# Adapters of the first block moved out of their own stage and into the two attentions beside it

## The chip, the cores and the metric

The kernel runs on one core of a Trainium2 chip. The time is the device time of one launch in microseconds (us); each number given for a kernel is the median of its runs. A profiled execution has a time of its own, and a span from its first to its last instruction.

## The reference

Four layers work on x of 4 batches x 512 tokens x 128 channels, with a context of 154 tokens for each batch. All is float32.

```
x = x + attention0(context, latents = norm(x))   # 16 heads of 64; keys and values from context and latents together
x = x + adapters(norm(x))                         # 8 experts of rank 16, the best 2 of each token
x = x + attention1(norm(x), context, mask)        # 16 heads of 8, masked over the context
x = x + ffn(norm(x))                              # 8 experts of width 352, the best 2 of each token
```

The adapters, which the change moves, are for each token:

```
gates = softmax(x @ Wr + br); the two largest, scaled so that they sum to 1
h_e   = gelu(x @ Wd[e] + bd[e])                   # tanh form
out   = sum over the two experts of w_e * (x + h_e @ Wu[e] + bu[e])
```

## The kernel before

Every engine has its own instruction list, written out by hand, and waits on semaphores where it needs another's result. The order in each list is the schedule; there is no planner. The stages are:

**First attention** (lines 532 to 549 on TensorE, 869 to 878 on ScalarE, 1184 to 1201 on VectorE, 1458 to 1464 on GpSimd). A unit is one pair of heads of one batch, 32 units; a step is 128 queries of a unit, 128 steps. In step t TensorE does the scores of t (`scores`, L473), turns the rest of the probabilities of t-2 (`turn_rest`, L494 to L496), does a side round if step t-1 has one (`side_of`), a quarter of the value matmuls of the unit before (`pv`, L512), turns the first eight tiles of the probabilities of t-1 (`turn_four`, L486, twice), and a projection round for a unit to come (`rounds_of`, L415 to L417). VectorE takes the two maxima of t (L1141), takes out the side round (`side_out`), makes low parts (L1121), copies turned probabilities (L1154) and inverts the sums (L1146). ScalarE copies the rest of the transposes of t-2 (`keep_rest`, L861), does the two exponentials of t (L845), copies the first four of t-1 (L854) and a projection's high part. The scores have one set of PSUM banks, so the scores of t+1 wait for the exponentials of t. Side rounds go through PSUM bank T1, which `turn_four` uses too, and TensorE waits in between until VectorE has emptied it. Side rounds are values ("v"), the output projection of the batch before ("wo", 8 matmuls for 128 tokens, at units 1 and 2 of the next batch) and the turning of the next latents ("xt").

**Adapter stage** (lines 551 to 603 on TensorE, 888 to 911 on ScalarE, 1203 to 1272 on VectorE). After the last unit: the output projection of batch 3 (L554), the norm of each batch (`norm_x`: moments L1025, a square root on ScalarE L827, then L1040), turning (L562), router logits (L569), hidden layer (L581) with Gelu (L900), the choice of the two experts on all 16 tiles at once (`top2`, 128x128 elements, L1226 to L1251, each operation waiting for the one before), turning and spreading the weights (L585, L590), up (L596, L597), and a second norm and turning for each batch. The loads for the second attention start when L554 is done (line 364).

**Second attention** (`unit1`, lines 702 to 742 on TensorE, 950 to 971 on ScalarE, 1327 to 1349 on VectorE, `spread` on GpSimd). 16 units, four for each batch, in a software pipeline: in unit u TensorE does the scores and values of u, the maxima of unit u+2 (`max1`, L646, four rounds, each waiting for VectorE's L1301 to take the one before), the projections of unit u+3 (`q1_proj` L612, `kv1_proj` L631) and turns the row maxima (`rows1`, L655). VectorE begins a unit by adding those to the queries (`q1_max`, L1309), and TensorE's next `q1_proj` waits for that since both use one bank. Units -2 and -1 fill the pipeline. At three of four units an extra round (`extra_of`) turns, turns back or projects a batch's result through bank KB.

**FFN** (lines 772 to 811). It is not changed but for the place of its third weight matrix in memory.

ScalarE's functions stand in tables: Exp, Sqrt and Gelu each need another one, and the program has an ACT_TABLE_LOAD ahead of an activation that needs a table which is not there. Copy and Identity need none.

Of the kernel before, what the change touches and what calls it, by code (L numbers as in the profile page):

```python
# [11 lines left out]
ALU = mybir.AluOpType  # L12
# [3 lines left out]
P = 128  # L16
# [90 lines left out]

def side_of(s):

    u, n = divmod(s, QT)  # L110
    b, i = divmod(u, PAIRS)
    if values_of(s)[1] is not None:
        return values_of(s)[1]
    if b > 0 and (i, n) in ((1, 1), (1, 2), (2, 0), (2, 1)):
        return "wo", b - 1, ((1, 1), (1, 2), (2, 0), (2, 1)).index((i, n))
    if b + 1 < B and (i, n) == (3, 0):
        return "xt", b + 1, 0
    return None
# [12 lines left out]
def build(nc, a, out):  # L131
    with ExitStack() as ctx:
# [3 lines left out]
        def sem(name):  # L136
# [52 lines left out]
        lg, gate, g2, eq, hot, wgt = (flat_prob[:, S + i * NT * E:S + (i + 1) * NT * E].rearrange("p (t e) -> p t e", e=E)  # L189
                                      for i in range(6))  # L190
        red = sb("red", [P, NT])
        wsum = sb("wsum", [P, NT])

# [3 lines left out]
        def carve(*shape):  # L197
# [18 lines left out]
        probm = carve(2, G1, S)  # L216
        probt = carve(2, S)
# [12 lines left out]
        assert used["n"] <= 2 * (2 * KT + 2) * S  # L230
# [14 lines left out]
        we2 = flat_v0[:, 11 * D + 4 * F:11 * D + 4 * F + 2 * NF * D].rearrange("p (a j d) -> p a j d", a=2, j=NF)  # L245
# [5 lines left out]
        wT = flat_big[0:E, 0:TOK]  # L251
# [3 lines left out]
        hidden = flat_big[:, TOK:2 * TOK]  # L255
        used["n"] = 0
# [13 lines left out]
            wo_last x1_done ln_ready xt_done xnT_done logits_done logit_ready gate_exp hT_done h_gelu  # L270
            wT_tr wT_done wb_done hw_done up_done x2_done second_loaded b_slots_done ctx1_ready
# [21 lines left out]
        for step in range(STEPS):  # L293
            for r, numbers, name in ((rounds_of(step), pr_no, "v_act"), (side_of(step), side_no, "v_dve")):
                if r is not None:
                    numbers[r] = len(numbers)
                    if r[0] == "v":
                        v_taken[name] += 1
                        v_no[r] = (name, v_taken[name])
        pr_order, side_order = list(pr_no), list(side_no)  # L300

        def wait_taken(eng, kind, w, c):

            name, n = {"q": ("q_lo", w + 1), "k": ("k_lo", 2 * w + c + 1), "v": v_no.get((kind, w, c)),
                       "wo": ("wo_added", QT * w + c + 1), "xt": ("kvf_ready", w + 1)}[kind]
# [7 lines left out]
        QB, KB, OB = 4, 5, 6  # L313
# [6 lines left out]
        def _(sp):  # L320
# [43 lines left out]
            sp.wait_ge(s["wo_last"], QT)  # L364
            for dst, src in ((wq1, a["Wq_slots"]), (wk1, a["Wk_slots"]), (own_group, a["tail_consts"])):
                sp.dma_start(dst, src).then_inc(s["second_loaded"], 16)
            for h in range(GH):
# [5 lines left out]
                             ).then_inc(s["second_loaded"], 16)  # L373
            load_expert(0, 0, "expert_even")
# [15 lines left out]
        def _(pe):  # L390
# [49 lines left out]
            def side(kind, w, c):  # L440
# [76 lines left out]
            pe.wait_ge(s["first_params"], 16 * N_FIRST)  # L517
            pe.wait_ge(s["lat_ready"], 1)
            for t in range(QT):
                last = tr(ps[:, T0, t * P:(t + 1) * P], xn[:, t, :], ident)  # L520
            last.then_inc(s["xt0_done"], 1)
            context_transposes(0, T1)
            projection("q", 0, 0)
            projection("k", 0, 0)
            projection("k", 0, 1)
            pe.wait_ge(s["lat_ready"], 2)
            for b in range(1, B):
                context_transposes(b, b - 1)
            pe.wait_ge(s["kvf_ready"], 1)
            pe.wait_ge(s["ct_taken"], B)  # L530

            for t in range(STEPS + QT + 1):
                if t < STEPS:
                    scores(t)
                if 2 <= t < STEPS + 2:
                    turn_rest(t - 2)
                if 1 <= t <= STEPS and side_of(t - 1) is not None:
                    if t > 1:
                        pe.wait_ge(s["ev1"], t - 1)
                    side(*side_of(t - 1))  # L540
                if t > QT:
                    pv((t - 1) // QT - 1, (t - 1) % QT)
                if 1 <= t <= STEPS:
                    turn_four(t - 1, 0)
# [1032 lines left out]
```

## Time and profile before

| | us |
|---|---|
| median of 3 runs | 1153.85 (1153.25 to 1153.9) |
| the profiled execution | 1153.61 |
| its span | 1151.8 |
| TensorE busy | 1068.4 (93%) |
| VectorE busy | 665.9 (58%) |
| ScalarE busy | 588.1 (51%) |
| GpSimd busy | 177.8 (15%) |

The mean granted clock of TensorE is 0.966 of its full 2.4 GHz. The profile has matmuls (PE) and weight loads (PEld) as two rows, of one engine. A float32 matmul appears as two instructions. Busy times of matmuls overlap at their ends, so the start of the next instruction is what tells a matmul's cost.

### The profile page before, as it was taken

How to read it: one execution, taken by the hardware profiler on the slowest of the kernel's cores; microseconds unless marked ns; L12 is line 12 of the kernel's file. 1: busy time of each engine (PE TensorE's matmuls, PEld its weight loads, DVE VectorE, ACT ScalarE, POOL GpSimd, SP SyncE). 2: the span in 40 equal slices, each digit the busy share in tenths (PEclk: the TensorE clock that was granted, in tenths of full speed). 3: DMA queues.
4: the chain of work that ended last, by engine and by line, in shares of the span. 5: the costliest groups of instructions: out<-in, count | busy, mean ns of one | idle time of the engine just before them, and what ended most of it. 6: DMA issues, size and time to landing. Idle time of an engine off the chain costs nothing.

```text
span 1151.8 us, 18380 instructions
## 1 busy us (share of the span) xinstructions
PE 1068.4 (93%) x6720; PEld 727.6 (63%) x6720; DVE 665.9 (58%) x1413; ACT 588.1 (51%) x1186; POOL 177.8 (15%) x515
## 2 busy tenths in 40 slices
PE   1899999999999999999999998968887699999998
PEld 1566666666666666666766655644444478888887
DVE  5666666656656566666556647556665565444443
ACT  0466666656666656666566643046665432222222
POOL 4321211112111112111111100024222000000000
PEclk9999999999999999999999997579999799999999
DMA  6000000000000000000000002000000000000001
GB/s 151 1 1 1 1 1 1 2 1 1 1 1 1 1 1 1 1 1 2 1 1 1 1 1 63 1 0 1 1 1 1 1 1 20 19 19 19 19 20 37
DMA packets 22752, 11.49 MB, mean 10 GB/s; under 512 B 7841, under 2 KB 22289, under 8 KB 22673
## 3 DMA queue, kind: packets, MB, share of 16 engines
q1 hardware_dynamic: 19553, 8.86, 3.0%
q10 hardware_dynamic: 3120, 1.57, 0.5%
q8 instruction: 50, 0.82, 0.3%
q14 instruction: 29, 0.24, 0.1%
HBM read 9.38 MB, written 1.05 MB: 9 GB/s over the span
## 4 chain that ended last, share of the span: by engine, by line
PE 86%; DVE 7%; ACT 4%; issue 2%; DMA 1%; POOL 0%; SPq 0%; DVEq 0%; ACTq 0%
PE ps L512 16%; PE ps L473 12%; PE ps L486 11%; PE ps L788 7%; PE ps L494 4%; PE ps L780 4%; PE ps L782 4%; PE ps L781 4%; PE ps L415 2%; PE ps L416 2%; PE ps L417 2%; PE ps L452 2%; PE ps L612 2%; ACT pT L917 2%; PE ps L675 1%
## 5 line engine op out<-in xcount | busy, mean ns | idle before, releaser
L1141 DVE TENSOR_REDUCE nmax<-ps 128x1 f32<-128x666 f32 x256 | 206.0, 846 | 94.6 <-PE ps L473 94.6
L845 ACT ACTIVATE prob<-ps,nmax 128x666 f32<-128x666 f32 x256 | 207.4, 820 | 11.5 <-DVE nmax L1141 11.5
L512 PE MATMUL ps<-pT,v 128*64 128x512 f32 x768 | 192.4, 609 | 0.7 <-DVE big L1160 0.7
L486 PEld LDWEIGHTS ps<-consts,prob 128*128 128x128 f32 x1024 | 110.0, 141 | 107.9 <-ACT prob L845 67.3
L1154 DVE COPY pT<-ps 128x512 f32<-128x512 f32 x128 | 88.6, 692 | 149.3 <-PE ps L486 149.3
L473 PE MATMUL ps<-qk 64*128 64x334 f32 x1536 | 155.6, 334 | 1.2 <-issue 0.8
L861 ACT COPY pT<-ps 128x512 f32<-128x512 f32 x128 | 75.0, 586 | 154.9 <-PE ps L496 154.9
L486 PE MATMUL ps<-consts,prob 128*128 128x128 f32 x1024 | 141.0, 280 | 4.8 <-DVE v L1128 4.6
L473 PEld LDWEIGHTS ps<-qk 64*128 64x128 f32 x1536 | 119.6, 189 | 36.3 <-issue 26.8
L1447 POOL COPY prob_tail<-prob 128x26 f32<-128x26 f32 x256 | 53.1, 207 | 401.0 <-ACT prob L845 401.0
L1005 ACT ACTIVATE pT<-ps 128x512 f32<-128x512 f32 x64 | 38.3, 598 | 132.3 <-PE ps L782 125.9
L1382 DVE TENSOR_TENSOR pT<-pT,ps 128x512 f32<-128x512 f32 (+1 forms) x96 | 65.7, 686 | 55.0 <-PE ps L782 36.4
L854 ACT COPY pT<-ps 128x512 f32<-128x512 f32 x128 | 75.3, 589 | 38.5 <-PE ps L486 36.4
L788 PEld LDWEIGHTS ps<-v,pT 128*128 128x128 f32 (+1 forms) x768 | 90.6, 191 | 4.1 <-DVE pT L1382 1.2
L788 PE MATMUL ps<-v,pT 128*128 128x128 f32 (+1 forms) x768 | 91.0, 274 | 0.8 <-DVE pT L1382 0.8
L512 PEld LDWEIGHTS ps<-pT,v 128*64 128x64 f32 x768 | 44.4, 135 | 63.8 <-issue 62.4
L780 PE MATMUL ps<-ws,qk 128*128 128x512 f32 (+1 forms) x192 | 79.8, 415 | 2.1 <-DVE pT L1382 1.7
L782 PE MATMUL ps<-ws,qk 128*128 128x512 f32 (+1 forms) x192 | 76.1, 396 | 0.0
L781 PE MATMUL ps<-ws,qk 128*128 128x512 f32 (+1 forms) x192 | 76.0, 396 | 0.0
L1301 DVE TENSOR_REDUCE nmax<-ps 128x4 bf16<-128x616 f32 x64 | 51.4, 803 | 35.5 <-PE ps L646 35.5
L1398 DVE SCALAR_TENSOR_TENSOR big<-ps,wcol,big 128x128 f32<-128x128 f32 x128 | 36.0, 344 | 60.1 <-PE ps L788 47.0
L932 ACT ACTIVATE pT<-ps,mcol 128x512 f32<-128x512 f32 x64 | 48.7, 780 | 37.2 <-PE ps L665 37.2
(199 smaller groups left out, 1550.8 us busy)
## 6 DMA issues: line engine op xcount, KB each, us to landing
v<-in_L_ffn_w_dram SPq DMA_DIRECT2D x8, 176.0 KB, 2.3
v<-in_L_ffn_v_dram SPq DMA_DIRECT2D x8, 176.0 KB, 2.3
big<-in_L_xattn_Wkv_dram ACTq DMA_DIRECT2D x2, 512.0 KB, 9.7
v<-in_L_ffn_w_dram SPq DMA_DIRECT2D x16, 64.0 KB, 2.3
out_dram<-big SPq DMA_DIRECT2D x4, 256.0 KB, 2.3
x<-in_x_dram SPq DMA_DIRECT2D x1, 768.0 KB, 10.1
big<-in_L_xattn_Wq_dram ACTq DMA_DIRECT2D x1, 512.0 KB, 5.8
wo<-in_L_xattn_Wo_dram SPq DMA_DIRECT2D x1, 512.0 KB
```

Of the source, the lines that this page charges most:

```text
L473: last = mm(ps[:, 2 * h + c, 0:KC], qs[r, u % 2, q], ks[r, u % 2, c * KO:c * KO + KC], start=(i == 0), stop=(i == 2))
L486: last = tr(ps[:, T0 + h, k * P:(k + 1) * P], prob[:, t % 3, h, k * P:(k + 1) * P], ident)
L512: last = mm(ps[DH0 * h:DH0 * h + DH0, PVB, :], v0[:, u // VP % 2, k, P * (u % VP) + DH0 * h:P * (u % VP) + DH0 * h + DH0], pT[:, u % 2, i, ...
L780: mm(o, w[:, 0, :], high, start=True, stop=False)
L781: mm(o, w[:, 0, :], low, start=False, stop=False)
L782: mm(o, w[:, 1, :], high, start=False, stop=True).then_inc(s[done], 1)
L788: last = mm(ps[:, 6 + i % 2, t * P:(t + 1) * P], hid[0:fn, i % 2, j, t * P:(t + 1) * P], we2[0:fn, (i // B) % 2, j, :], start=(j == 0), st ...
L845: af(prob[:, t % 3, h, :].rearrange("p (c k) -> p c k", c=2), scores_view(h), ACT.Exp, bias=nmax[:, t % 3, h:h + 1], accum_out=den[:, t % ...
L854: cp(pT[:, u % 2, 0:QT, n * P:(n + 1) * P], ps[:, T0, :].rearrange("p (k q) -> p k q", k=QT)).then_inc(s["ev0"], 1)
L861: cp(pT[:, u % 2, 2 * QT:2 * KT + 2, n * P:(n + 1) * P], ps[:, T0, :].rearrange("p (k q) -> p k q", k=4)).then_inc(s["ev2"], 1)
L1141: rd(nmax[:, t % 3, h:h + 1], scores_view(h), AX.XY, ALU.max, negate=True).then_inc(s["m_done"], 1)
L1154: tc(pT[:, u % 2, QT:2 * QT, n * P:(n + 1) * P], ps[:, T1, :].rearrange("p (k q) -> p k q", k=QT)).then_inc(s["ev1"], 1)
```

## The change

- The adapters of batches 0 to 2 become side rounds of the first attention, seven for each batch: "xa" (turn norm(x)), "lo" (logits), "hd" (hidden), "wt" (turn the weights), "wb" (spread them over the experts' rows), "up", "xb" (turn the norm of the new x). A table, ADAPTER_STEPS, says which step has which; all go through bank T1. VectorE does the norms and the choice of experts in pieces at the ends of steps (`adapters_between`), ScalarE has a square root after steps 77, 108 and 121, and a Gelu at the end of steps 83, 95 and 113.
- The output projection of batch 3 stands in unit -2 of the second attention, behind the first maximum matmul; the adapters of batch 3 are spread over its units -1 to 8 in the same seven rounds, through bank KB (which is T1 now). The second norm of batch 3 is done by unit 8, and its tokens are needed first by the projection of unit 12.
- The first projections of the second attention (`q1_proj(0)`, `kv1_proj(0)`) stand ahead of the last value matmuls of the first one. The weights of the second attention load when unit 27 of the first has its values.
- The adapters' routing works on 128x32 elements, a batch at a time. All four batches' adapters do the same arithmetic as before.
- GpSimd multiplies the values' tails after the keys and not before, clears vm and vt when unit 30 has its values, and adds the output bias to batches 0 to 2 and, later, to batch 3.
- The banks of the second attention are QB 7, KB 5 and OB 4 and 6 (before 4, 5, and 6 and 7); its buffers move within the same memory.

```diff
+ADAPTER_STEPS = {80: ("xa", 0), 81: ("lo", 0), 82: ("hd", 0), 88: ("wt", 0), 89: ("wb", 0), 90: ("up", 0),
+                 92: ("xa", 1), 93: ("lo", 1), 94: ("hd", 1), 100: ("wt", 1), 106: ("wb", 1), 108: ("up", 1),
+                 109: ("xa", 2), 110: ("lo", 2), 112: ("hd", 2), 117: ("wt", 2), 118: ("wb", 2), 119: ("up", 2),
+                 122: ("xb", 0), 123: ("xb", 1), 124: ("xb", 2)}
+ADAPTER_EARLY = {0: "lo", 3: "wt", 4: "wb", 5: "up", 8: "xb"}
+ADAPTER_LATE = {-1: "xa", 0: "hd"}
...
# TensorE: a round
+            def adapter_round(kind, c):
+                if kind in ("xa", "xb"):
+                    pe.wait_ge(s["ln1_ready" if kind == "xa" else "ln2_ready"], c + 1)
+                    for t in range(QT):
+                        last = tr(ps[:, T1, t * P:(t + 1) * P], xn[:, QT * c + t, :], ident)
+                elif kind == "lo":
+                    pe.wait_ge(s["xa_done"], c + 1)
+                    for t in range(QT):
+                        last = mm(ps[:, T1, t * E:(t + 1) * E], turned_x[:, t * P:(t + 1) * P], wr0[:], start=True, stop=True)
+                elif kind == "hd":
+                    last = mm(ps[:, T1, :], wd[:].rearrange("p e r -> p (e r)"), turned_x, start=True, stop=True)
+                elif kind == "wt":
+                    pe.wait_ge(s["aw_done"], c + 1)
+                    for t in range(QT):
+                        last = tr(ps[0:E, T1, t * P:(t + 1) * P], adapter_wgt[:, t, :], ident)
+                elif kind == "wb":
+                    pe.wait_ge(s["wT_done"], c + 1)
+                    last = mm(ps[:, T1, :], expert_of_row, wT, start=True, stop=True)
+                else:
+                    pe.wait_ge(s["hw_done"], c + 1)
+                    for t in range(QT):
+                        o = ps[:, T1, t * P:(t + 1) * P]
+                        mm(o, hidden[:, t * P:(t + 1) * P], wu[:], start=True, stop=False)
+                        last = mm(o, wT[:, t * P:(t + 1) * P], bu[:], start=False, stop=True)
+                return last
...
# TensorE, first attention
+                if t == STEPS + 1:
+                    pe.wait_ge(s["second_loaded"], 16 * LOADS1)
+                    q1_proj(0)
+                    pe.wait_ge(s["ev1"], STEPS)
+                    kv1_proj(0)
                 if t > QT:
                     pv((t - 1) // QT - 1, (t - 1) % QT)
...
# TensorE, unit1
                 if ahead:
                     max1(z, 0)
+                if u == -2:
+                    pe.wait_ge(s["o_done"], UNITS0)
+                    for t in range(QT):
+                        for j in range(PAIRS):
+                            last = mm(ps[:, OB[0], t * P:(t + 1) * P], big[:, (UNITS0 - PAIRS + j) % RING, t * P:(t + 1) * P],
+                                      wo0[:, j, :], start=(j == 0), stop=(j == PAIRS - 1))
+                    last.then_inc(s["wo_last"], 1)
+                if u in ADAPTER_EARLY:
+                    kb_free(ADAPTER_EARLY[u], B - 1, 0)
+                    adapter_round(ADAPTER_EARLY[u], B - 1).then_inc(s["side_done"], 1)
                 if next_one:
                     q1_proj(y)
...
+                if u in ADAPTER_LATE:
+                    kb_free(ADAPTER_LATE[u], B - 1, 0)
+                    adapter_round(ADAPTER_LATE[u], B - 1).then_inc(s["side_done"], 1)
...
# ScalarE, at the end of step t
+                if t in (77, 108, 121):
+                    roots(*{77: (0, 2 * QT), 108: (2 * QT, 3 * QT), 121: (0, 3 * QT)}[t])
+                if ADAPTER_STEPS.get(t - 1, ("", 0))[0] == "lo":
+                    adapter_gates(ADAPTER_STEPS[t - 1][1])
+                if ADAPTER_STEPS.get(t - 1, ("", 0))[0] == "hd":
+                    adapter_gelu(ADAPTER_STEPS[t - 1][1])
...
# ScalarE, at the end of unit u
+                if u in (-2, 6):
+                    roots(NT - QT, NT)
+                if u == 0:
+                    adapter_gates(B - 1)
+                    adapter_gelu(B - 1)
...
# VectorE, at the end of step t
+            def adapters_between(t):
+                if t in (75, 76, 107):
+                    c = {75: 0, 76: 1, 107: 2}[t]
+                    dve.wait_ge(s["wo_added"], QT * (c + 1))
+                    ln_moments(c, {75: None, 76: (0, 2 * QT), 107: (2 * QT, 3 * QT)}[t])
+                if t in (78, 109):
+                    inverse(*{78: (0, 2 * QT), 109: (2 * QT, 3 * QT)}[t])
+                if t in (78, 79, 109):
+                    ln_apply({78: 0, 79: 1, 109: 2}[t], "ln1_ready")
+                for c, first in enumerate((83, 95, 112)):
+                    if first <= t < first + 6:
+                        adapter_weights(c, t - first + 1)
+                if t in (92, 111, 120):
+                    c = {92: 0, 111: 1, 120: 2}[t]
+                    dve.wait_ge(s["x2_done"], c + 1)
+                    ln_moments(c, {92: None, 111: None, 120: (0, 3 * QT)}[t])
+                if t == 122:
+                    inverse(0, 3 * QT)
+                if t in (122, 123, 124):
+                    ln_apply(t - 122, "ln2_ready")
...
# VectorE, in unit1
                 if z < UNITS1:
                     take_max1(z, 3)
+                if u == -1:
+                    inverse(NT - QT, NT)
+                    ln_apply(B - 1, "ln1_ready")
+                if u in ADAPTER_LATE:
+                    side_out(ADAPTER_LATE[u], B - 1, 0)
+                if u in (1, 2):
+                    for part in range(3 * u - 2, 3 * u + 1):
+                        adapter_weights(B - 1, part)
+                if u == -2:
+                    dve.wait_ge(s["wo_last"], 1)
+                    xb = x[:, NT - QT:NT, :]
+                    tt(xb, xb, ps[:, OB[0], :].rearrange("p (t d) -> p t d", t=QT), ALU.add).then_inc(s["x1_done"], 1)
+                    dve.wait_ge(s["x1_done"], 1)
+                    ln_moments(B - 1, (NT - QT, NT))
+                if u == 5:
+                    dve.wait_ge(s["x2_done"], B)
+                    ln_moments(B - 1, (NT - QT, NT))
+                if u == 7:
+                    inverse(NT - QT, NT)
+                    ln_apply(B - 1, "ln2_ready")
```

`adapter_weights` is the routing of before in six parts of three to five operations, on 128x32 elements.

## Rows read from the trace of the kernel before

**Rows 1.** Windows: us, busy (instructions) of each engine, granted clock, DMA share, GB/s.

```profile
core 0: us, PE busy (x) PEld busy (x) DVE busy (x) ACT busy (x) POOL busy (x), PEclk, DMA share, GB/s
448.00:676.00 228.00, 228.00 (x1601) 145.07 (x1600) 138.37 (x243) 146.39 (x319) 33.02 (x139) 1.00 0.00 1
...
701.00:755.00 54.00, 46.89 (x143) 29.93 (x143) 31.09 (x116) 15.07 (x26) 5.45 (x15) 0.62 0.09 22
755.00:770.00 15.00, 11.29 (x36) 6.55 (x36) 9.00 (x13) 6.10 (x11) 3.51 (x6) 0.64 0.00 0
770.00:899.00 129.00, 105.75 (x539) 59.09 (x537) 77.00 (x141) 84.17 (x142) 34.49 (x41) 0.98 0.00 1
```

**Rows 2.** Timeline at the hand-over: start, us, engine, line, operation [idle before <-releaser].

```profile
681.87 5.37 PE L512 MATMUL ps<-pT,v 128*64 128x512 f32 x24 [0.58 <-DVE big L1160]
688.02 7.41 PE L554 MATMUL ps<-wo,big 128*128 128x128 f32 x64 [0.78 <-DVE big L1160]
...
728.84 1.84 POOL L1494 MEMSET pT<- 128x1024 f32 x2 [50.21 <-DVE x L1269]
...
755.02 0.52 PE L646 MATMUL ps<-ws 128*128 128x308 f32 x2 [4.05 <-POOL k_tails L1488]
```

**Rows 3.** Timeline of weight loads: the first ones of the scores of six steps.

```profile
206.16 0.91 PEld L473 LDWEIGHTS ps<-qk 64*128 64x128 f32 x12 [0.20 <-issue]
210.35 0.77 PEld L473 LDWEIGHTS ps<-qk 64*128 64x128 f32 x10 [0.20 <-ACT prob L845]
...
224.43 0.91 PEld L473 LDWEIGHTS ps<-qk 64*128 64x128 f32 x12 [0.20 <-issue]
230.41 0.77 PEld L473 LDWEIGHTS ps<-qk 64*128 64x128 f32 x10 [0.20 <-issue]
...
668.76 0.91 PEld L473 LDWEIGHTS ps<-qk 64*128 64x128 f32 x12 [0.17 <-issue]
672.49 0.62 PEld L473 LDWEIGHTS ps<-qk 64*128 64x128 f32 x5 [0.17 <-issue]
```

**Rows 4.** Timeline of TensorE: transposes and logits at full clock.

```profile
695.27 1.04 PE L562 MATMUL ps<-consts,xn 128*128 128x128 f32 x8
...
699.25 1.95 PE L569 MATMUL ps<-wr,big 128*128 128x8 f32 x16
```

**Rows 5.** Timeline of ScalarE and VectorE where steps of the first attention begin.

```profile
463.73 0.59 ACT L861 COPY pT<-ps 128x512 f32<-128x512 f32 x1 [1.55 <-PE ps L496]
...
522.04 0.59 ACT L861 COPY pT<-ps 128x512 f32<-128x512 f32 x1 [1.12 <-PE ps L496]
...
652.57 1.61 DVE L1141 TENSOR_REDUCE nmax<-ps 128x1 f32<-128x666 f32 x2 [0.81 <-PE ps L473]
653.15 0.59 ACT L861 COPY pT<-ps 128x512 f32<-128x512 f32 x1 [1.27 <-PE ps L496]
653.64 0.82 ACT L845 ACTIVATE prob<-ps,nmax 128x666 f32<-128x666 f32 x1
```

**Rows 6.** Timeline of ScalarE: a table load, the square root behind it, and Gelu.

```profile
689.52 1.28 ACT L827 ACT_TABLE_LOAD   x1 [7.61 <-DVE mv L1046]
690.81 0.22 ACT L827 ACTIVATE sd<-mv 128x16 f32<-128x16 f32 x1
...
709.51 0.69 ACT L900 ACTIVATE pT<-ps,cols 128x512 f32<-128x512 f32 x1
```

**Rows 7.** Timeline of VectorE: moments, normalising, one routing operation.

```profile
687.96 0.86 DVE L1025 BATCH_NORM_STATS2 stats<-x 128x6 f32<-128x128 f32 x4
...
691.28 1.11 DVE L1040 TENSOR_SCALAR xn<-x,mv,rstd 128x128 f32<-128x128 f32 x4
...
708.23 0.29 DVE L1232 TENSOR_REDUCE red<-prob 128x16 f32<-128x128 f32 x1 [0.38 <-ACT prob L886]
```

**Rows 8.** Timeline of a unit of the second attention: two starts of q1_max, and ScalarE's longest wait.

```profile
796.32 0.69 DVE L1309 TENSOR_TENSOR ws<-ws,ps 128x512 fp32r<-128x512 f32 x1 [0.23 <-PE ps L655]
798.45 0.78 ACT L932 ACTIVATE pT<-ps,mcol 128x512 f32<-128x512 f32 x1 [2.67 <-PE ps L665]
...
804.33 0.69 DVE L1309 TENSOR_TENSOR ws<-ws,ps 128x512 fp32r<-128x512 f32 x1 [0.51 <-PE ps L655]
```

More of the change, by code:

```diff
@@ L529, in _ @@
[L529 to L544, printed above, removed]
-                    if side_of(t - 1) is not None:
-                        wait_taken(pe, *side_of(t - 1))
-                    turn_four(t - 1, 1)
-                if t < STEPS and rounds_of(t) is not None:
-                    projection(*rounds_of(t))
@@ new lines, in _ @@
+            pe.wait_ge(s["lat_ready"], 1)
+            for t in range(QT):
+                last = tr(ps[:, T0, t * P:(t + 1) * P], xn[:, t, :], ident)
+            last.then_inc(s["xt0_done"], 1)
+            context_transposes(0, T1)
+            projection("q", 0, 0)
+            projection("k", 0, 0)
+            projection("k", 0, 1)
+            pe.wait_ge(s["lat_ready"], 2)
+            for b in range(1, B):
+                context_transposes(b, b - 1)
+            pe.wait_ge(s["kvf_ready"], 1)
@@ new lines, in transpose_xn, with router @@
+            def transpose_xn(c):
+                pe.wait_ge(s["ln_ready"], c + 1)
+                for t in range(QT):
+                    last = nc.tensor.transpose(ps[:, 4 + c, t * P:(t + 1) * P], xn[:, QT * c + t, :], ident)
+                last.then_inc(s["xt_done"], 1)
+            def router(c, w, copies):
+                pe.wait_ge(s["xnT_done"], copies)
+                for t in range(QT * c, QT * c + QT):
+                    last = mm(ps[:, 1, t * E:(t + 1) * E], xnT[:, t * P:(t + 1) * P], w[:], start=True, stop=True)
+                if c == B - 1:
+                    last.then_inc(s["logits_done"], 1)
@@ new lines, in _ @@
+            dve.wait_ge(s["ct_done"], 1)
+            context_out(0, T1)
+            dve.wait_ge(s["x_rest"], 16)
+            first_stats(1, 2, 3)
+            tc(identb[:], ident)
+            tc(neg_place[:], consts[0:1, C_PLACE:C_PLACE + P])
+            inverse(LN, B * LN)
+            first_apply([tile for b in range(1, B) for tile in sources(b)[QT:LN]])
+            low("q", 0, 0)
+            low("k", 0, 0)
+            low("k", 0, 1)
+            for b in range(1, B):
+                dve.wait_ge(s["ct_done"], b + 1)
+                context_out(b, b - 1)
```

517 lines of the change are left out of this document (250 added, 267 removed).

## The prediction, on record before the result

> **What bounds the kernel now.** I read the stages by windows first, then the timeline where one stage hands over to the next, then the lengths of single steps. In the first attention TensorE is busy for all of the 228.0 us looked at while VectorE and ScalarE have 39% and 36% free [rows 1]: what is added there on TensorE is paid in full, what is added on the others is free until it touches the chain below. Between the last value matmul and the first matmul of the second attention's maxima lies the adapter stage, from 687.2 (681.87 + 5.37) to 755.02 us: 67.8 us, most of it at a granted clock of 0.62, in which the engines wait for each other in turn [rows 1, 2]. The second attention has TensorE busy for 105.8 of 129.0 us; it is a loop of waits between TensorE, VectorE and ScalarE rather than one full engine [rows 1].
>
> A step of the first attention starts with its score matmuls. A light step takes 4.19 us (206.16 to 210.35), one with eight 128x128 matmuls of a side round 5.98 (224.43 to 230.41), one near the end with nothing to fill it 3.73 (668.76 to 672.49) [rows 3]. So a side round is paid in full (1.79), and 3.73 is the floor that the chain scores, maximum, exponential, next scores sets. The other step lengths that I use come from the same rows of other steps: 4.43, 4.60, 5.06, 5.13 and 5.29.
>
> **The change, part by part.**
>
> *Removed:* the 67.8 us.
>
> *Adapters of batches 0 to 2, TensorE.* At full clock a 128x128 float32 matmul takes 0.22 (7.41 / 32), also with 8 columns (1.95 / 8 is 0.24, less its last one's tail); a transpose 0.11 (8 in 1.04, less the tail); a pass of 512 columns 0.45 (5.37 for 24 passes, two side by side), so a 512-column matmul 0.90 [rows 2, 4]. A batch: turning x 0.44, logits 0.89, hidden 0.90, turning weights 0.44, spreading them 0.90, up 1.79, turning the new x 0.44: 5.80. Three batches: +17.4.
>
> *Their ScalarE work.* Sqrt three times (after steps 77, 108, 121) and Gelu three times (after 83, 95, 113) stand between Exps, so each brings two table loads of 1.28 [rows 6]. The first load and the function run in ScalarE's idle time before it keeps the rest of the transposes, 1.55 or 1.27 us (1.12 where a copy of the values comes before) [rows 5]; the Exp load comes right ahead of the exponential, which starts 0.49 after that copy, and is paid by the chain. The step after has a floor of 3.73 + 1.28 + (1.28 + function − idle), the function 0.22 for Sqrt and 0.69 for Gelu, and 0.05 for handing over. Step 78: 5.29 against 4.19, +1.1. Step 84: 5.48 against 4.43, +1.05. Step 96: 5.91 against 5.13, +0.8. Step 109: 5.4 against 6.8, as it has the up round: nothing. Step 114: 5.76 against 4.19, +1.55. Step 122: 5.3 against 4.19, +1.1. Together +5.6. From below this is 0 (loads hidden), from above six times 2.57 + 0.7, some 20.
>
> In the Trainium skill, "ScalarE: Activation LUTs", section "What ACT_TABLE_LOAD costs", a switch is given as 1.28 us of load and 1.38 of drain. The trace has the load at 689.52 and the Sqrt at 690.81, 1.29 later: no drain is seen there [rows 6]. By the page these steps would cost some 15 us more in sum; the row decides.
>
> *Their VectorE work.* Moments and variance of four tiles take 1.56 (687.96 to the load that waits for them at 689.52), normalising four 1.11 plus 0.2; a routing step on 128x32 some 0.22, an estimate between the 0.29 of 128x128 and nothing [rows 6, 7]. They stand ahead of the next maximum, where VectorE idles 0.81 (0.35 to 1.05 in other steps) and the maximum may come 0.2 late without moving the exponential [rows 5]. The largest overflow (1.56 − 0.45 − 0.2, 0.9) falls into steps of 5 us, well over floor + 0.9. Only near step 124 does it show: +0.5. Bounds: 0 and, if the overflow of all some 25 pieces were paid, 8.
>
> *Hand-over.* q1 and kv1 of unit 0 now go ahead of the last 24 passes: 0.90 + 0.75 less the 0.58 that TensorE idled there [rows 2], +1.0. kv1 waits for GpSimd's zeroing (1.84 for two fills [rows 2]), which starts as unit 30's values end, some 2.7 before; I take it as just in time. The loads of the second attention's weights move to unit 27's end, some 50 us ahead: nothing.
>
> *Last output projection (32 matmuls, 7.2) and batch 3 in the second attention.* Before, the projection lay beside the norms; now it stands in unit −2 behind the first maximum. That unit took 7.1 (755.0 to 762.1) and now takes 13.2: 0.6, wait, 7.2, q1 0.9, then three rounds of matmul, maximum 0.8 and slot copies, rows 0.4: +6.1. Behind it VectorE adds x (0.7) and takes moments (1.56) before q1_max, less 0.6 idle: +1.7. Unit −1: normalising 1.3 and turning 0.44 ahead of rows, less what a full clock gives back there: +1.5. A unit is 8.0 (796.32 to 804.33), and VectorE idles only 0.23 to 0.51 before q1_max, which TensorE's q1 waits for [rows 8]: what VectorE does at a unit's end is paid less 0.4, what TensorE does early in a unit lies beside q1_max (0.7). Unit 0: logits 0.3, hidden 0.4, and Gelu: it can only start about 4.6 after the unit's last exponential would have let the next begin; against ScalarE's idle of 2.67 that costs 1.5; 2.2 in all. Units 1 and 2: eleven routing operations each, 2.4 − 0.4: 2.0 each. Unit 3: weights 0.7. Unit 4: 0.4. Unit 5: up 1.1 and moments 1.1. Unit 6: two loads and Sqrt, 2.8 against 2.67: 0.2. Unit 7: 0.9. Unit 8: 0. Units 0 to 8: +10.6. Bounds for the whole of batch 3 (19.9): below, only the projection and half the rest, 13; above, the rest doubled, 34.
>
> *Sum:* −67.8 + 17.4 + 5.6 + 0.5 + 1.0 + 6.1 + 1.7 + 1.5 + 10.6 = −23.4. The profiled execution took 1153.61 (span 1151.8), 0.2 below the median of 1153.85: 1130.2. The FFN is as before.
>
> **The rivals.**
> *Inserts cheaper:* the loops absorb them, table loads included. For it: no insert's cost is seen in the trace before. Against: the idle times are smaller than most inserts. 1130 − 5.6 − 7: 1118.
> *Inserts dearer:* table loads cost their full 2.57 each pair in the first attention (+10), or batch 3's pieces stall a second engine each (+8). For it: ScalarE's order puts the Exp load on the chain. 1138 to 1148.
> *Slower than before, by the clock:* batch 3's waits make TensorE sparse enough to be throttled in units 0 to 8. The granted clock was 0.64 on average in 755 to 770 (TensorE busy 75%), and 0.98 in 770 to 899 (82%) [rows 1]. A unit has some 7 us of TensorE work; at half clock that is 14, +5 a unit; from five such units on the gain is gone, with nine it is 1175. Against: the inserts add as much matmul work as waiting. The Trainium skill ("TensorE: Matmul & The Clock Gate", "What's actually happening") has the throttled clock as the default that only activity lifts, which is the rule that speaks for this rival; the low clock of the adapter stage agrees.
> *The change merely moves the stage:* if batch 0 to 2 waited for something late, the gap would stay. Against: x of batch 2 is complete at step 106, some 100 us before the end.
>
> **How the numbers follow.** Forecast 0.62; cheaper 0.12; dearer 0.18; clock 0.05; merely moved 0.03. Same means within 0.2% (2.3 us), about what a measurement tells apart. Slower 0.06, same 0.02, faster 0.92. The range, 1118 to 1145, takes in the cheaper case and most of the dearer one; the bounds of the unknown costs (−5.6 − 7, +10 + 8) are a little wider at the top.
>
> **What would show it.** First attention: the last maximum some 23.5 later than 674.7; step 84 at 5.5, step 114 at 5.8, steps 91 and 109 at 7.1 and 6.8; table loads 1.28 long with an idle TensorE behind. Between the last value matmul and the first 128x308 matmul under 1 us. Unit −2 near 15 us, units 1 and 2 near 10. It is wrong if the first attention grows by less than 15 or more than 32, or if the clock stays at half beyond unit 1.

## The result, and the profile after

| | before | after |
|---|---|---|
| median of the runs, us | 1153.55 | 1143.69 |
| lowest to highest | 1153.04 to 1153.9 | 1143.49 to 1148.16 |
| profiled execution (span) | 1153.61 (1151.8) | 1148.16 (1146.0) |
| mean granted clock | 0.966 | 0.973 |

The ratio is 0.9924, 95% interval 0.9905 to 0.9942. The kernel is faster by 9.9 us where 23.4 were forecast. The profiled execution of after is the longest of its four (the others took 1143.5 to 1143.8), so 4.5 of what its trace shows is not in the median; below it is estimated where that lies.

Windows of after (columns as in [rows 1]): steps 77 to 118, then units −2, −1 and the start of 0, then units 2 to 13 with 35 us of what follows the second attention:

```profile
core 0: us, PE busy (x) PEld busy (x) DVE busy (x) ACT busy (x) POOL busy (x), PEclk, DMA share, GB/s
429.00:667.00 238.00, 231.97 (x1558) 147.10 (x1556) 159.71 (x367) 150.85 (x309) 35.71 (x132) 0.99 0.02 4
...
725.00:755.00 30.00, 23.05 (x119) 17.18 (x117) 15.28 (x35) 7.97 (x13) 3.51 (x6) 0.74 0.13 37
770.00:930.00 160.00, 127.50 (x631) 78.48 (x630) 101.85 (x243) 89.40 (x147) 29.00 (x36) 0.90 0.00 1
```

The stage at a clock of 0.62 [rows 1] is gone. The 0.90 of the last window can't be set against the 0.98 of [rows 1], which ends before a slow stretch that both kernels have behind the second attention (0.76 in 35 us of either). From the first maximum of unit 0 to the end of the second attention the clock is 0.93 (751.03 to 894.75) where it was 0.98 (770.19 to 899.00). The hand-over, against [rows 2] (timeline of TensorE, same columns):

```profile
717.99 1.02 PE L585 MATMUL ps<-big,v 128*128 128x512 f32 x2
...
720.01 5.37 PE L572 MATMUL ps<-pT,v 128*64 128x512 f32 x24
725.31 0.55 PE L627 MATMUL ps<-ws 128*128 128x308 f32 x2
```

The first maximum follows the last value matmul with nothing between. The balance of the two profiled executions, from the first weight load of the scores of steps 75 and 127 and of each unit's first maximum:

| stretch | before | after | difference | forecast |
|---|---|---|---|---|
| steps 75 to 126 of the first attention | 254.92 | 291.87 | +36.95 | +23.5 |
| last scores to the second attention's first maximum | 82.49 | 15.95 | −66.54 | −66.8 |
| units −2 to 12 | 126.42 | 151.83 | +25.41 | +19.9 |
| from there to the end | 270.39 | 268.83 | −1.56 | 0 |

The removed stage was right to 0.3. The inserts were too cheap: by 13.4 in the first attention, by 5.5 in the second. Two places show how. First the up round of batch 0 in step 91 and what follows it (timeline of TensorE; L516 reads 128 rows of `wu`, L517 the 8 rows of `bu`; x2 is one float32 matmul in two passes):

```profile
504.37 0.39 PE L516 MATMUL ps<-wu,kvc 128*128 128x128 f32 x2
504.68 0.48 PE L517 MATMUL ps<-bu,kvf 8*128 8x128 f32 x2
505.10 0.49 PE L516 MATMUL ps<-wu,kvc 128*128 128x128 f32 x2
...
507.18 0.55 PE L517 MATMUL ps<-bu,kvf 8*128 8x128 f32 x2
507.66 3.52 PE L572 MATMUL ps<-pT,v 128*64 128x512 f32 x8
```

Behind the first one the matmuls follow each other in 0.41 to 0.42 where I had 0.22, so the round takes 3.3 and not 1.79; then eight value passes take 3.52 where they take 1.94 elsewhere: the clock has gone to half. The trace of before had shown this pace, in the same matmuls at half clock, and I had not read it (timeline of TensorE, before):

```profile
722.20 0.80 PE L596 MATMUL ps<-wu,pT 128*128 128x128 f32 x2
722.93 0.79 PE L597 MATMUL ps<-bu,pT 8*128 8x128 f32 x2
723.65 0.80 PE L596 MATMUL ps<-wu,pT 128*128 128x128 f32 x2
```

0.72 to 0.73 from one to the next, where twice 0.22 is 0.44. In the changed kernel step 91 is 10.09 (502.74 to 512.83) against 5.29 before and 7.1 forecast; step 109 is 9.81 against 5.04 before and 6.8 forecast.

Second, the units. Windows from maximum to maximum, before for units 1 to 3, then after for units −2 to 3 and 5:

```profile
778.92:788.32 9.40, 7.11 (x40) 3.99 (x38) 6.05 (x12) 5.98 (x11) 7.47 (x7) 1.00 0.00 0
788.32:796.07 7.75, 6.74 (x36) 3.86 (x37) 4.83 (x8) 5.28 (x9) 1.99 (x4) 1.00 0.01 2
796.07:804.08 8.01, 6.51 (x36) 3.50 (x33) 4.78 (x8) 4.61 (x8) 1.53 (x2) 1.00 0.00 0
```

```profile
725.31:739.21 13.90, 11.05 (x83) 9.32 (x82) 5.27 (x8) 3.10 (x5) 1.60 (x3) 1.00 0.28 79
739.21:751.03 11.82, 7.72 (x22) 4.76 (x23) 7.51 (x23) 4.86 (x8) 1.91 (x4) 0.52 0.00 1
751.03:762.50 11.47, 10.77 (x44) 6.76 (x43) 6.61 (x12) 5.27 (x10) 2.69 (x3) 0.76 0.00 1
762.50:771.69 9.19, 7.53 (x40) 3.92 (x38) 5.75 (x14) 8.11 (x13) 4.12 (x6) 1.00 0.01 2
771.69:783.90 12.21, 9.19 (x35) 5.22 (x36) 7.87 (x19) 6.27 (x11) 3.15 (x5) 0.72 0.00 0
783.90:795.01 11.11, 8.63 (x40) 4.57 (x37) 8.52 (x22) 4.61 (x8) 1.53 (x2) 0.85 0.00 0
...
803.99:816.03 12.04, 12.02 (x60) 7.58 (x58) 6.71 (x17) 4.61 (x8) 1.75 (x3) 0.86 0.00 1
```

Read the granted clock beside the length: every unit over 11 us but the first has less than full clock. Unit 1 is no longer than before; its routing is paid in unit 2, where TensorE waits for it (weight loads of TensorE):

```profile
771.69 0.30 PEld L627 LDWEIGHTS ps<-ws 128*128 128x128 f32 x2 [0.25 <-issue]
775.23 0.50 PEld L585 LDWEIGHTS ps<-big,v 128*128 128x128 f32 x2 [3.24 <-DVE ws L1329]
```

Loads that took 0.30 take 0.50 behind that wait. L1329 is `q1_max`, which stands behind the routing in VectorE's list.

The theories for the experiments were these four, each with its own place: the up round costs by its change of row count; VectorE's gated sums stand ahead of work that TensorE waits for; six routing parts in two units make a wait that also costs the clock; and units −1 and 0 are long by the clock. The rivals: 8-row matmuls are slow by themselves, table loads are what was mis-sized, and the units' lengths are chains in which the clock hardly counts.

### The profile page after: what moved, and what is told of

The parts are those of the page before. It is cut to its first block, busy times and chain, and to the rows that moved or that the text cites. A ratio compares the mean times of both kernels' runs of the same rounds, so it can differ in the third digit from the quotient of the medians.

```text
span 1146.0 us, 18519 instructions
## 1 busy us (share of the span) xinstructions
PE 1062.5 (93%) x6720; PEld 722.2 (63%) x6720; DVE 682.8 (60%) x1495; ACT 598.5 (52%) x1187; POOL 180.2 (16%) x515
## 3 DMA queue, kind: packets, MB, share of 16 engines
HBM read 9.38 MB, written 1.05 MB: 9 GB/s over the span
## 4 chain that ended last, share of the span: by engine, by line
PE 82%; DVE 9%; ACT 6%; issue 2%; DMA 1%; SPq 0%; DVEq 0%; ACTq 0%
PE ps L572 15%; PE ps L533 12%; PE ps L546 11%; PE ps L825 8%; PE ps L817 4%; PE ps L819 4%; PE ps L818 4%; PE ps L554 4%; PE ps L446 2%; PE ps L447 2%; PE ps L448 2%; PE ps L483 2%; PE ps L585 2%; PE ps L660 1%; PE ps L646 1%
## 5 line engine op out<-in xcount | busy, mean ns | idle before, releaser
L572 PE MATMUL ps<-pT,v 128*64 128x512 f32 x768 | 195.3, 617 | 0.8 <-DVE big L1293 0.7
L1550 POOL COPY prob_tail<-prob 128x26 f32<-128x26 f32 x256 | 56.1, 220 | 417.1 <-ACT prob L882 417.1
```

The costliest lines, as they stand in the source:

```text
L572: last = mm(ps[DH0 * h:DH0 * h + DH0, PVB, :], v0[:, u // VP % 2, k, P * (u % VP) + DH0 * h:P * (u % VP) + DH0 * h + DH0], pT[:, u % 2, i, ...
```

## Experiments

The first four share one set of runs of before (median 1153.62), the next four another (1153.77), the last three a third (1153.52). Each edit is made to the changed kernel unless said otherwise.

**1. The bias matmuls on 128 rows.**

```diff
-        bu = sb("bu", [E, D])
+        bu = sb("bu", [P, D])
...
-                        last = mm(o, wT[:, t * P:(t + 1) * P], bu[:], start=False, stop=True)
+                        last = mm(o, kvf[:, t * P:(t + 1) * P], bu[:], start=False, stop=True)
...
+            g.memset(bu[:], 0.0).then_inc(s["bu_zero"], 1)
```

> The bias matmul of the up round (8 rows) is padded with zero rows to 128 rows; order, number and result of the matmuls stay. Theory A (matmuls that alternate between 128 and 8 rows can't have their weights loaded ahead: 3.33 us for 16 instructions where equal ones take 1.79): steps 91, 109 and 120 shrink by about 1.5 each, and as TensorE is then dense, the half clock behind the up rounds of steps 91 and 109 is gone too (1.6 each where it falls). Unit 5 shrinks by 1.5. Together 6 to 9 under the changed kernel's 1143.7, so 1135 to 1138. Rival B (two matmuls into one accumulation, or the throttle alone, make it slow): the up round keeps its 3.3 and the time stays within 1 of 1143.7.

Measured: 1138.58 us, ratio 0.9871 (0.985 to 0.9892): 5.1 faster than the changed kernel, somewhat less than the 6 to 9 expected. Its up round in step 91 (timelines of TensorE; L517 and L518 are the two matmuls, and PEld is the weight load of the first):

```profile
503.50 0.30 PEld L517 LDWEIGHTS ps<-wu,kvc 128*128 128x128 f32 x2
503.61 0.39 PE L517 MATMUL ps<-wu,kvc 128*128 128x128 f32 x2
503.84 0.39 PE L518 MATMUL ps<-bu,kvf 128*128 128x128 f32 x2
...
505.49 1.94 PE L573 MATMUL ps<-pT,v 128*64 128x512 f32 x8
```

And a weight load of the changed kernel's round, whose matmul starts at the same time (504.68 above):

```profile
504.68 0.29 PEld L517 LDWEIGHTS ps<-bu,kvf 8*128 8x128 f32 x2
```

The matmuls take 0.22 to 0.23 each, on sixteen times the rows for the bias. With equal rows the load starts 0.11 ahead of its matmul, beside the one before; with alternating rows it does not. Steps 91 and 109 are 7.09 and 6.83, the forecast's 7.1 and 6.8, and the clock does not fall in steps 75 to 126. Unit 5 goes from 12.03 to 9.53; 1.5 of that is the pace (it took 11.07 in experiment 2, alternating and without half clock).

**2. The gated sums of x later.**

```diff
-                    for t in range(QT * c, QT * c + QT):
-                        ins = stt(x[:, t, :], xn[:, t, :], wsum[:, t:t + 1], x[:, t, :], ALU.mult, ALU.add)
-                    link(dve, ins)
...
+                if t in (89, 101, 118):          # in adapters_between
+                    gated_x({89: 0, 101: 1, 118: 2}[t])
```

> For batches 0 to 2 the four multiply-adds of the weight round (1.1 us on VectorE) move behind the step's copies and sums, to the end of the same step. Theory A (in the changed kernel they stand ahead of the low part that TensorE's projection waits for, 0.92 idle): steps 89, 101 and 118 go from 6.46, 6.45 and 5.91 to about 5.5, 5.5 and 4.8 with at most 0.3 back in the step after: 2 to 3 us less, 1141 to 1142. Rival B (weights come late from the routing, so TensorE waits for them): steps keep their lengths, no change.

Measured: 1142.09 us, 0.99 (0.9879 to 0.9921). Steps 89, 101 and 118 fall from 6.46, 6.45 and 5.91 to 5.50, 5.48 and 4.73: 3.1 in all. The medians differ by 1.6 only. The mean clock was 0.976 in all four executions here, and 0.977 to 0.979 in the changed kernel's three that were not profiled: by my estimate 2 to 7 us more at half clock (the difference, times 1141, over 0.5), where one stretch of 3.4 behind an up round cost 1.65. So the missing 1.5 may be clock time; that is not shown. VectorE in step 89 of the changed kernel, and TensorE's load that waits for it:

```profile
494.35 0.67 DVE L1185 COPY kvf<-ps 8x512 f32<-8x512 f32 x1
494.95 1.12 DVE L1187 SCALAR_TENSOR_TENSOR x<-xn,wsum,x 128x128 f32<-128x128 f32 x4
496.10 0.69 DVE L1148 TENSOR_TENSOR qk<-ps,qk 128x512 fp32r<-128x512 f32 x1
```

```profile
496.84 0.19 PEld L446 LDWEIGHTS ps<-kvh,ws 128*128 128x128 f32 x1 [0.92 <-DVE qk L1148]
```

The four sums are needed by nobody for two steps; the subtraction behind them is what the projection's second part waits for.

**3. No Gelu.**

```diff
-                af(hidden, hidden, ACT.Gelu_apprx_tanh).then_inc(s["h_gelu"], 1)
+                af(hidden, hidden, ACT.Identity).then_inc(s["h_gelu"], 1)
```

> Leaves out the Gelu of the adapters (Identity in its place, in all four batches), so that four pairs of table loads are gone and the Sqrt ones stay. Theory A (the Exp load ahead of the exponential is paid by the chain): steps 84 and 85 lose 1.4 together, 96 and 97 1.05, 114 and 115 1.8, unit 0 and 1 some 1.5: 5 to 6 us less, 1138 to 1139. Rival B (a drain of another 1.38 for each load is hidden in the steps): 8 or more less. Rival C (loads hidden, the lengths come from VectorE's pieces): under 1.5 less.

Measured: 1140.02 us, 0.9885 (0.9863 to 0.9906): 3.7 faster than the changed kernel, where 5 to 6 were expected. Steps 84 and 85 fall by 0.51 and 0.79, 96 and 97 by 0.26 and 0.79, 114 and 115 by 1.04 and 0.80: 4.2 for three Gelus, where the forecast had 3.4 (1.05, 0.8, 1.55) and put all of it into the first step of each pair. Batch 3's Gelu, by the prediction 1.5 in unit 0, took nothing off unit 0 (11.45) and 0.9 off unit 1 (8.31).

**4. Batch 3's routing in six pieces over three units**, with the gated sums late.

```diff
-ADAPTER_EARLY = {0: "lo", 3: "wt", 4: "wb", 5: "up", 8: "xb"}
-ADAPTER_LATE = {-1: "xa", 0: "hd"}
+ADAPTER_EARLY = {0: "lo", 4: "wb", 5: "up", 8: "xb"}
+ADAPTER_LATE = {-1: "xa", 0: "hd", 3: "wt"}
...
+                if u in (1, 2, 3):
+                    adapter_weights(B - 1, 2 * u - 1)
+                    adapter_weights(B - 1, 2 * u)
+                if u == 4:
+                    gated_x(B - 1)
...
-                if u in (1, 2):
-                    for part in range(3 * u - 2, 3 * u + 1):
-                        adapter_weights(B - 1, part)
```

The new place is ahead of `take_max1(z, 1)`, the old one at the unit's end.

> As e2, and for batch 3: the routing's six parts stand two and two in units 1, 2 and 3 behind the first maximum, where VectorE waits 1 to 2 us for TensorE, not at the ends of units 1 and 2; weights turned late in unit 3, the multiply-adds in unit 4. Theory A (work at a unit's end holds q1_max and so TensorE, and the idle TensorE is then throttled): units 1 to 3, 9.18, 12.22 and 11.11, come to about 9.4, 8.5 and 9: 5 to 6 less from this and 2.5 from e2, 1135 to 1137; no half clock in units 2 and 3. Rival B (any piece costs its length, wherever it stands): units 1 to 3 keep their sum of 32.5 within 1, and the time is that of e2.

Measured: 1135.63 us, 0.9842 (0.982 to 0.9864). Its units 1 to 4, windows:

```profile
756.31:765.50 9.19, 7.54 (x40) 3.92 (x38) 6.93 (x19) 8.11 (x13) 4.14 (x6) 1.00 0.01 2
765.50:773.67 8.17, 6.91 (x36) 3.94 (x37) 6.64 (x16) 6.29 (x11) 3.15 (x5) 1.00 0.00 0
773.67:782.13 8.46, 6.96 (x40) 3.83 (x38) 6.77 (x17) 4.61 (x8) 1.53 (x2) 1.00 0.00 0
782.13:791.12 8.99, 7.92 (x42) 4.23 (x40) 7.15 (x14) 6.55 (x11) 1.53 (x2) 1.00 0.00 0
```

Units 1 to 3 take 25.8 against 32.5: the same routing, 6.7 cheaper. (VectorE is busy for 20.3 in them against 22.1; the four gated sums, 1.1, went to unit 4, which takes 8.99 against 8.98.) Where VectorE's work lies behind the unit's first maximum it is hidden; at the unit's end it is paid, and the wait that it makes was followed by half clock. The wait and the clock went together, so how the 6.7 divides between them is not shown.

Besides, 1.0 of the wait in unit 2 has a cause of its own. In the changed kernel a copy of the routing takes 1.19 instead of 0.18 while GpSimd multiplies beside it, and `q1_max` comes later by that (see the last section); in the new place the loss is 0.4.

**5. The three edits together** (1, 2 and 4).

> All three edits together: the bias matmuls of the up rounds on 128 rows, the gated sums of x later, the routing of batch 3 in six pieces over units 1 to 3. Theory (the mis-sized terms are separate and each is paid where it stands): the gains add, 5.0 (1143.6 to 1138.6) and 8.0 (1143.6 to 1135.6) give 1130.6, with steps 91 and 109 near 7.1 and 6.8 and no half clock before the last scores. Rival (part of both gains is the same clock time, which only moves): 1133 to 1135, with a stretch of half clock back in the first attention or a new one in the units.

Measured: 1128.16 us, 0.9781 (0.9768 to 0.9794). The gains add, and a little more (1130.6 expected): 15.5 faster than the changed kernel.

**6. Without batch 3's rounds.**

```diff
-ADAPTER_EARLY = {0: "lo", 3: "wt", 4: "wb", 5: "up", 8: "xb"}
-ADAPTER_LATE = {-1: "xa", 0: "hd"}
+ADAPTER_EARLY = {8: "xb"}
+ADAPTER_LATE = {}
```

> Leaves out what batch 3 adds to units -1 to 5 but for its moments and norms: no turning of x, logits, hidden, weights or up rounds, no routing on VectorE, no gate exponential and no Gelu. Prices them together. If my sum was right but for units 0 to 3, these parts cost 15 to 18 (units 0 to 5 fall from 65.6 in all to 48 to 50): 1126 to 1129. Rival (the units are longer because TensorE stands at half clock after unit -2, whatever is inserted): units 0 to 5 stay above 54, and the time is 1132 or more. Units -2 stays at 13.9 under both.

Measured: 1130.13 us, 0.9801 (0.9782 to 0.982). Units 0 to 5 fall by 13.9, from 65.0 to 51.1, where 48 to 50 were expected; with unit −1, from 11.83 to 9.60, it is 16.1. The time is 1.1 above the expected, and 13.6 under the changed kernel's. The rival (units 0 to 5 above 54) falls. What remained is units −1 and 0 at 9.60 and 9.70 against 8.09 and 8.74 before, at a clock of 0.56 and 0.73 (windows of this kernel):

```profile
737.05:746.65 9.60, 6.77 (x18) 3.90 (x19) 6.56 (x19) 4.15 (x8) 1.92 (x4) 0.56 0.00 1
746.65:756.35 9.70, 8.60 (x35) 4.76 (x33) 5.56 (x11) 5.90 (x11) 1.83 (x3) 0.73 0.00 1
```

**7. No tables in the first attention**: Identity for its three Sqrts and three Gelus.

> Identity in place of the three Sqrts and the three Gelus inside the first attention (batch 3's Gelu and Sqrt stay), so that no table is loaded between exponentials there. With no Gelu steps 75 to 127 took 286.1 against 291.9. If each pair of loads costs what I read off the step lengths (Sqrt: 1.42 in steps 78 and 79, 0 in step 109, 1.42 less 0.44 in steps 122 and 123), these steps take 283.7, 2.4 less than without the Gelus alone. Rival (step 109's load counts too, since the up round and the half clock lie beside it): 282.3 or less.

Measured: 1137.26 us, 0.987 (0.9848 to 0.9892). Steps 75 to 126 took 281.87. Against no Gelu (286.11) that is 4.24, but 1.69 of it is step 91, which had no half clock here (8.44 against 10.13); the rest, 2.55, is steps 78, 79, 122 and 123 and near the 2.4 expected. The sum alone would have met the rival's 282.3 or less; the steps one by one tell them apart. Step 109 is 8.18 with and without its load: that pair was free. ScalarE in step 78 of the changed kernel, and of this one:

```profile
434.16 1.28 ACT L864 ACT_TABLE_LOAD   x1
435.45 0.21 ACT L864 ACTIVATE sd<-mv 128x8 f32<-128x8 f32 x1
435.57 0.57 ACT L898 COPY pT<-ps 128x512 f32<-128x512 f32 x1
436.15 1.28 ACT L882 ACT_TABLE_LOAD   x1
437.45 0.82 ACT L882 ACTIVATE prob<-ps,nmax 128x666 f32<-128x666 f32 x1
```

```profile
432.71 0.21 ACT L864 ACTIVATE sd<-mv 128x8 f32<-128x8 f32 x1
434.08 0.58 ACT L898 COPY pT<-ps 128x512 f32<-128x512 f32 x1 [1.15 <-PE ps L556]
434.56 0.82 ACT L882 ACTIVATE prob<-ps,nmax 128x666 f32<-128x666 f32 x1
```

**8. Up rounds with 8 rows throughout.**

```diff
-                        mm(o, hidden[:, t * P:(t + 1) * P], wu[:], start=True, stop=False)
+                        mm(o, hidden[0:E, t * P:(t + 1) * P], wu[0:E, :], start=True, stop=False)
```

> The up rounds' first matmuls read 8 of their 128 rows (the rest of the sum over rows is left out), so that all 16 matmuls of a round have 8 rows; nothing else is changed. Theory (the price is paid for the change between 128 and 8 rows from one matmul to the next, 0.208 for each): without the change a round takes 16 x 0.11 = 1.8 and step 91 is 7.1 to 7.5 if the clock stays, as with all rows at 128. Rival (a matmul of 8 rows is itself slow, 0.30 beside 0.11): 16 of them take 4.8, and steps 91, 109 and 120 are 1.5 longer than in the changed kernel.

Measured: 1139.43 us, 0.9871 (0.9856 to 0.9887). Its up round in step 109 (timeline of TensorE):

```profile
608.91 0.38 PE L517 MATMUL ps<-bu,kvf 8*128 8x128 f32 x2
609.13 0.38 PE L516 MATMUL ps<-wu,kvc 8*128 8x128 f32 x2
```

The matmuls take 0.22 to 0.23 each, as with 128 rows throughout. The rival falls: 8 rows are not slow, the change from one row count to the other is. Step 109 is 7.02 (6.83 at 128 rows, 8.18 alternating at full clock): one change in and one out cost 0.19 together, the eight of an alternating round 1.35, so some 0.1 to 0.2 each. Step 91 is 8.91, with a stretch of half clock behind the round.

**9. Batch 3's x turned a unit later**, on top of the three edits.

```diff
-ADAPTER_EARLY = {0: "lo", 4: "wb", 5: "up", 8: "xb"}
-ADAPTER_LATE = {-1: "xa", 0: "hd", 3: "wt"}
+ADAPTER_EARLY = {0: "xa", 1: "hd", 4: "wb", 5: "up", 8: "xb"}
+ADAPTER_LATE = {0: "lo", 3: "wt"}
...
                 if u == 0:
                     adapter_gates(B - 1)
+                if u == 1:
                     adapter_gelu(B - 1)
```

> On top of the three edits together (1128.2): batch 3's x is turned early in unit 0 in place of at the end of unit -1, its logits at the end of unit 0, and hidden and Gelu early and late in unit 1. Theory (at the end of unit -1 TensorE waits for VectorE's normalising with nothing beside it, and with no adapter rounds at all units -1 and 0 took 9.6 and 9.7 against 11.8 and 11.5): units -1 and 0 fall by 2.5 together, unit 1 gains 0.9 for Gelu or less, 1126 to 1127. Rival (the rounds cost the same wherever they stand, as VectorE has no slack in any unit): the sum of units -1 to 2 stays 40.6 within 0.7, and the time is 1128.

Measured: 1125.98 us, 0.9761 (0.9748 to 0.9775). Units −1 to 2 take 9.59, 10.80, 8.51 and 10.59 against 11.82, 11.46, 9.19 and 8.18. 2.9 came off units −1 and 0 and 0.7 off unit 1, but unit 2 grew by 2.4, with half clock in 763.0 to 766.4. So the place counts, as expected, yet these four units are only 1.2 shorter together, between the theory's 1.6 or more and the rival's 0.7 or less. The medians differ by 2.2, and that they meet the forecast is partly luck: from unit 13 on, where nothing was changed, this profiled execution takes 268.8 and that of the three edits 270.8 (268.8 to 272.1 over all experiments).

**10. Unread matmuls in TensorE's waits**, on top of the three edits: 18 in unit −2, 15 in unit −1 (in each 2 ahead of the third maximum's matmuls, 5 behind them and 4 behind the fourth's; the others near the unit's end).

```diff
+            def fill(n):
+                for _ in range(n):
+                    mm(ps[:, OB[1], 0:P], ident, ident, start=True, stop=True)
```

> On top of the three edits together (1128.2): 33 matmuls of 128x128 whose result nobody reads, in the waits of TensorE in units -2 and -1. Theory (TensorE's waits in unit -2 bring the clock to half about 2 us into unit -1, and half clock then costs some 3 us): the clock falls later or for a shorter stretch, units -1 and 0 take 20 to 21 in all against 23.3, and the time is 1125 to 1127 if unit -2 doesn't grow. Rival (the units' lengths are set by the chain of maxima between TensorE and VectorE, in which the clock hardly counts): units -1 and 0 keep their lengths whatever the clock, or grow by the fillers that don't fit, and the time is 1128 to 1131.

Measured: 1125.33 us, 0.9752 (0.9739 to 0.9766). Windows of units −2 to 0 of the three edits, then of the same with the filler:

```profile
714.25:728.14 13.89, 11.02 (x83) 9.31 (x81) 5.27 (x8) 3.11 (x5) 1.59 (x3) 1.00 0.27 79
728.14:739.97 11.83, 7.67 (x23) 4.77 (x24) 7.51 (x23) 4.87 (x8) 1.91 (x4) 0.53 0.00 1
739.97:751.42 11.45, 10.87 (x44) 6.89 (x43) 6.61 (x12) 5.27 (x10) 2.68 (x3) 0.74 0.00 1
```

```profile
715.94:731.13 15.19, 14.86 (x119) 13.49 (x118) 6.50 (x16) 3.11 (x5) 1.98 (x4) 1.00 0.26 72
731.13:739.55 8.42, 7.95 (x56) 6.52 (x55) 6.22 (x15) 4.76 (x8) 1.53 (x2) 1.00 0.00 1
739.55:749.15 9.60, 8.24 (x46) 4.83 (x43) 6.58 (x12) 5.27 (x10) 2.68 (x3) 1.00 0.01 3
```

The clock stays at 1.00; units −1 and 0 take 18.0 against 23.3, unit −2 grows by 1.3. The chain rival falls: half clock cost these two units 5.3, more than the 3 I had put on it. Less the 1.3, that is 4.0 in the profiled executions; the medians differ by 2.8.

**11. Both.**

> Both of the above together. Theory: if the clock counts and the place counts, 1124 to 1126. Rival (neither): 1128 to 1131.

Measured: 1124.06 us, 0.9737 (0.9722 to 0.9752), the fastest median: units −2 to 2 take 49.4 (15.19, 7.74, 8.91, 8.51, 9.01) against 54.6 with the three edits alone. It is 29.5 us below the kernel before. Against the filler alone (its runs 1123.97 to 1125.75, these 1121.55 to 1125.72) the 1.3 is within the spread.

## Why the prediction was wrong

The forecast said 1130.2 and the kernel takes 1143.7: the sign is right, and more than half of the gain is missing. The stage that was taken out was priced rightly; what failed is the price of the inserts, first of all "up 1.79" in TensorE's term and "less what a full clock gives back there" in batch 3's. By the prediction's own signs it is wrong too: the first attention grows by 36.95, more than 32 (33.7 without the two stretches of half clock), and half clock is found beyond unit 1. That 1143.7 still lies inside the range is partly luck, since the range reached up to 1145 for dear table loads. By its own steps, in the profiled executions:

- *Removed, hand-over.* Right: −66.54 against −66.8. GpSimd's zeroing was in time.
- *TensorE of batches 0 to 2: the step that failed first.* "Up 1.79" took 16 passes at the pace of matmuls with equal rows [rows 4], while the trace of before had the round itself, at half clock and 0.72 a matmul: some 0.36 at full clock by that, 2.9 for the round, and 3.3 measured. At full clock the alternation adds 1.35 a round (8.44, 8.18 and 7.57 against 7.09, 6.83 and 6.21 in steps 91, 109 and 120): 4.05. The half clock behind it in steps 91 and 109 adds 1.65 and 1.63: 3.3. The changed kernel's other executions need not have these stretches. Their mean clock was 0.977 to 0.979 against 0.973, some 9 to 14 us less at half clock (an estimate: the difference, times 1146, over 0.5). The stretches behind the up rounds of steps 91 and 109 and unit 5 last 10.2 and cost 1.65, 1.63 and 0.96 (12.03 against 11.07 in unit 5): 4.2, near the 4.5 by which the profiled execution is longer. Which steps of the others ran at half clock was not seen.
- *Their VectorE work.* "+0.5" counted what overflows the next maximum, and overlooked what stands in VectorE's list behind the gated sums of the weight rounds, a subtraction that TensorE waits for: 3.1 (experiment 2).
- *Their table loads.* +5.6 forecast, 6.7 measured (4.2 for Gelu, 2.55 for Sqrt): 1.1 over. The mechanism was right: each pair's second load is paid by the chain, and one pair at the up round is free. But the first steps cost less than forecast (step 78 is 4.81 and not 5.29, step 84 4.94 and not 5.48), and the step after the paid one is late as well (79, 85, 97, 115, 123: 0.5 to 0.8 each). So the rival of full price, 2.57 a pair, was wrong; no drain beside the 1.28 is seen here either: the Sqrt follows its load in 1.29 (434.16 to 435.45).
- These make 11.6 of the 13.4 by which the first attention exceeds the forecast. Spreading the weights adds 1.05 and not 0.90 (steps 90, 107 and 119), 0.45 in all; it too is a matmul of 8 rows between some of 128, which was not tested by itself; some 1.4 over many steps were not looked into.
- *Last output projection and unit −2.* 7.8 forecast (6.1 and 1.7), 6.8 measured.
- *Units −1 and 0.* 3.7 forecast, 6.5 measured. "Less what a full clock gives back there" was the failure: there was no full clock to give back. Unit −1 ran at 0.52 and unit 0 at 0.76; with the clock held up they took 5.3 less (experiment 10, on top of the three edits), for 1.3 more in unit −2.
- *Units 1 to 3.* 4.7 forecast, 7.35 measured (32.5 against 25.2). I charged units 1 and 2 VectorE's overflow less 0.4 and left out what comes with it: half clock behind the waits (0.72 and 0.85 in units 2 and 3), and the 1.0 that VectorE loses beside GpSimd. Hidden behind the first maximum the same work costs 0.7 in all (experiment 4).
- *Unit 5.* 2.2 forecast, 2.7 measured: up round and half clock again, 2.5 of the 12.03 going with experiment 1. Units 4 and 6 to 12 cost 2.1 where 1.5 was forecast, which agrees by chance: unit 6 is 1.4 longer (0.2 forecast), unit 7 no longer (0.9 forecast), and unit 9 0.9 shorter.

The rival "slower by the clock" was thus the right mechanism at a smaller scale. I had priced it as all or nothing, over nine units, and given it 0.05; it acts in single stretches (3.4 to 17.1 us in the changed kernel's two attentions), behind some of the places where an insert leaves TensorE waiting or pacing slowly. "Inserts dearer" had the right time, 1138 to 1148, with the wrong items: batch 3's waits yes, table loads with 1.1 of their 10.

## What to carry to other kernels

Price an inserted round from its own rows, at whatever clock they stand, and not from like matmuls with other neighbours: a change in the number of rows between matmuls costs, and padding a small operand with zero rows to the neighbours' count can be cheaper than the small one. Put VectorE's inserted work where VectorE waits within the loop, and look at what is queued behind each piece, not only at the sum. An insert that makes TensorE wait may be paid for twice, by the wait and by the clock after it; where the wait can't go, matmuls that nobody reads may keep the clock up and cost less than they save (1.3 against 5.3 here).

## What was not expected of the hardware

- Alternating 128 and 8 rows, at full clock: 0.41 to 0.42 from matmul to matmul; 128 throughout or 8 throughout: 0.22 to 0.23.
- Of 18 alternating up rounds in the first attention of six profiled kernels, six were followed by half clock, in the same kernel text at one step and not at another; of the 15 rounds with 128 rows throughout in five kernels none was, of the 3 with 8 rows one. What decides it for a round is open.
- The waits at the end of unit −2 (TensorE's weight loads wait 0.6, 1.4 and 1.2 or 1.3 us between short matmuls) come with half clock in all ten profiled kernels with this unit and no filler. It begins 1.9 us before to 1.4 behind the start of unit −1 and lasts 13.7 to 20.5 us, in one of them with 3.4 of full clock in between; in the two with the filler the clock stays full.
- A VectorE copy of 128x32 takes 1.19 us at unit 1's end, 0.18 a few rows on. It does so (1.18 to 1.19) in all six profiled kernels that have the routing there, and in each GpSimd has begun a multiplication of 1.27 to 1.28 just before (at 771.58 in the changed kernel); the copy ends 0.03 behind it. In experiments 4, 5 and 10, with the routing elsewhere, the copy takes 0.18, but a multiplication of 128x32 that starts beside GpSimd's takes 0.58 to 0.59 and not 0.19, and also ends just behind it; a reduction beside it takes 0.18 as ever. No run moved GpSimd's work away, so this is read from the traces alone:

```profile
771.70 1.19 DVE L1207 COPY kvf<-kvf 128x32 f32<-128x32 f32 x1
...
774.05 0.18 DVE L1216 COPY kvf<-kvf 128x32 f32<-128x32 f32 x1
```
